# Attention's output projection as three rounded products of split operands

## The diff under test

Each operand of the projection is split into a part rounded to float32r and the rest: `wh`, `wl` once for `wo`, `ah`, `al` for each tile of `at`. ScalarE writes the rounded parts, VectorE subtracts them from the originals. Every float32 matmul becomes three float32r matmuls into the same bank: ah*wh, ah*wl, al*wh. The projection now waits for `al` in place of the load. ScalarE rounds tile t+1 ahead of the root of tile t, and VectorE makes the rest of tile t+1 ahead of `norm` of tile t. The semaphore `s_pr` starts two higher, and the waits on it move with it.

```diff
@@ -689,6 +689,10 @@
             wo = sb(st, "wo", [P, HG, HID])
             gw = sb(st, "gw", [P, KC, NE])
             at = sb(st, "at3", [P, 2, HG, P])
+            ah = sb(st, "ah3", [P, 2, HG, P], f32r)
+            al = sb(st, "al3", [P, 2, HG, P], f32r)
+            wh = sb(st, "woh", [P, HG, HID], f32r)
+            wl = sb(st, "wol", [P, HG, HID], f32r)
             xs = sb(st, "xs3", [P, 2, HID])
             xt = sb(st, "xt3", [P, 2, KC, P])
             y = sb(st, "y3", [P, 2, HID])
@@ -700,7 +704,8 @@
             s_w = sem(st, "s3_w")
             s_ld = [sem(st, f"s3_ld{r}") for r in range(2)]
             s_st = [sem(st, f"s3_st{r}") for r in range(2)]
-            s_pr, s_y = sem(st, "s3_pr"), sem(st, "s3_y")
+            s_pr, s_y, s_ah, s_al = sem(st, "s3_pr"), sem(st, "s3_y"), sem(st, "s3_ah"), sem(st, "s3_al")
+            s_wh, s_wl3 = sem(st, "s3_wh"), sem(st, "s3_wl")
             s_x1, s_tx, s_xc, s_g, s_gc = (sem(st, "s3_x1"), sem(st, "s3_tx"), sem(st, "s3_xc"), sem(st, "s3_g"),
                                            sem(st, "s3_gc"))
             s_ln, s_var, s_std = sem(st, "s3_ln"), sem(st, "s3_var"), sem(st, "s3_std")
@@ -739,11 +744,12 @@
             @block.tensor
             def _(pe):
                 def project(t, i, r):
-                    pe.wait_ge(s_ld[r], 32 * i + 32)
+                    pe.wait_ge(s_al, t + 1)
                     pe.wait_ge(s_y, t + 2)
                     for k in range(HG):
-                        mm = nc.tensor.matmul(psum[:, 1, :], at[:, r, k, :], wo[:, k, :],
-                                              start=(k == 0), stop=(k == HG - 1))
+                        for m, (a, b) in enumerate(((ah, wh), (ah, wl), (al, wh))):
+                            mm = nc.tensor.matmul(psum[:, 1, :], a[:, r, k, :], b[:, k, :],
+                                                  start=(k == 0 and m == 0), stop=(k == HG - 1 and m == 2))
                     mm.then_inc(s_pr, 1)
 
                 def turn_x1(t, r):
@@ -763,6 +769,7 @@
 
 
                 pe.wait_ge(s_w, 80)
+                pe.wait_ge(s_wl3, 1)
                 project(0, 0, 0)
                 project(1, 0, 1)
                 turn_x1(0, 0)
@@ -788,20 +795,38 @@
                     act.wait_ge(s_var, t + 1)
                     nc.scalar.activation(std[:, r:r + 1], mv[:, r, 1:2], ACT.Sqrt).then_inc(s_std, 1)
 
+                def round_attention(t, i, r):
+                    act.wait_ge(s_ld[r], 32 * i + 32)
+
+                    act.wait_ge(s_pr, t + 1)
+                    nc.scalar.activation(ah[:, r, :, :], at[:, r, :, :], ACT.Copy).then_inc(s_ah, 1)
+
                 act.sem_inc(s_xc, 1)
+                act.sem_inc(s_pr, 2)
+                act.wait_ge(s_w, 80)
+                nc.scalar.activation(wh[:, :, :], wo[:, :, :], ACT.Copy).then_inc(s_wh, 1)
+                round_attention(0, 0, 0)
+                round_attention(1, 0, 1)
                 root(0, 0)
+                round_attention(2, 1, 0)
                 root(1, 1)
                 copy_x1(0, 0)
-                with act.Fori(1, NT // 2) as i:
+                with act.Fori(1, NT // 2 - 1) as i:
                     for r in range(2):
+                        round_attention(2 * i + r + 1, i + r, 1 - r)
                         root(2 * i + r, r)
                         copy_x1(2 * i + r - 1, 1 - r)
+                for t in (NT - 2, NT - 1):
+                    if t == NT - 2:
+                        round_attention(NT - 1, NT // 2 - 1, 1)
+                    root(t, t % 2)
+                    copy_x1(t - 1, (t - 1) % 2)
                 copy_x1(NT - 1, 1)
 
             @block.vector
             def _(dve):
                 def norm(t, i, r):
-                    dve.wait_ge(s_pr, t + 1)
+                    dve.wait_ge(s_pr, t + 3)
 
                     nc.vector.tensor_tensor(y[:, r, :], psum[:, 1, :], xs[:, r, :], ALU.add).then_inc(s_y, 1)
                     dve.wait_ge(s_y, t + 3)
@@ -822,14 +847,31 @@
                     nc.vector.tensor_copy(logits[:, ds(t, 1), :].rearrange("p t e -> p (t e)"),
                                           psum[:, 3, 0:NE]).then_inc(s_gc, 1)
 
+                def rest_of_attention(t, r):
+                    dve.wait_ge(s_ah, t + 1)
+                    nc.vector.tensor_tensor(al[:, r, :, :], at[:, r, :, :], ah[:, r, :, :].bitcast(f32), ALU.subtract
+                                            ).then_inc(s_al, 1)
+
                 dve.sem_inc(s_y, 2)
                 dve.sem_inc(s_gc, 1)
+                dve.wait_ge(s_wh, 1)
+                nc.vector.tensor_tensor(wl[:, :, :], wo[:, :, :], wh[:, :, :].bitcast(f32), ALU.subtract
+                                        ).then_inc(s_wl3, 1)
+                rest_of_attention(0, 0)
+                rest_of_attention(1, 1)
                 norm(0, 0, 0)
+                rest_of_attention(2, 0)
                 norm(1, 0, 1)
-                with dve.Fori(1, NT // 2) as i:
+                with dve.Fori(1, NT // 2 - 1) as i:
                     for r in range(2):
+                        rest_of_attention(2 * i + r + 1, 1 - r)
                         norm(2 * i + r, i, r)
                         keep_logits(2 * i + r - 2)
+                for t in (NT - 2, NT - 1):
+                    if t == NT - 2:
+                        rest_of_attention(NT - 1, 1)
+                    norm(t, NT // 2 - 1, t % 2)
+                    keep_logits(t - 2)
                 keep_logits(NT - 2)
                 keep_logits(NT - 1)
 
```

## The computation

```python
def _L0_attn_ref(hidden_states, Wq, Wk, Wv, Wo):
    ...                                   # q, k (rope), v; causal softmax
    attn = jnp.einsum('bhqk,bokd->bhqd', probs, v)
    attn = attn.transpose(0, 2, 1, 3).reshape(b, t, HID)
    return attn @ Wo.T                    # the output projection, 512 x 512

x = L0_attn_hidden_states                 # (4, 2048, 512) float32
x = _layernorm(x + _L0_attn_ref(x, ...))
x = _layernorm(x + _L0_ffn_ref(x, ...))   # shared expert and 2 of 8 routed experts
```

## Where the time went without the edit

| | |
|---|---|
| time, median of 3 runs (lowest to highest) | 5170.39 us (5163.52 to 5171.06) |
| profiled execution, its time | 5173.09 us |
| its span in the trace | 5171.4 us |
| TensorE busy (PE) | 4500.9 us, 87% |
| VectorE busy (DVE) | 2634.6 us, 51% |
| ScalarE busy (ACT) | 1858.0 us, 36% |
| four float32 matmuls of the projection, L745, 512 instructions | 232.2 us |

### Its profile

How to read it: one execution, slowest core, us unless ns; L and a number is a source line. 1 busy time by engine, 2 the same in 40 slices (tenths; PEclk the granted TensorE clock), 3 DMA queues, 4 the chain that set the end, 5 groups by cost and what they waited for, 6 DMA issues and landing times. The chain is left out here.

```text
span 5171.4 us, 72477 instructions
## 1 busy us (share of the span) xinstructions
PE 4500.9 (87%) x23588; PEld 2952.7 (57%) x23589; DVE 2634.6 (51%) x4360; ACT 1858.0 (36%) x3446; POOL 1857.2 (36%) x1271
## 2 busy tenths in 40 slices
PE   6869999999999999999899688888999999998500
PEld 5654444444444444444355477776888878887500
DVE  4338877787768776877345522222222212221177
ACT  1215566556655665566511111111222222222100
POOL 0004566566756676566600161000111111111055
PEclk9879999999999999999999799999999999999755
DMA  4453122222223121211144422223111131112378
GB/s 165 167 153 77 59 69 64 73 75 65 71 63 83 59 77 53 73 59 54 57 163 168 166 77 78 79 79 116 57 61 57 61 142 57 61 57 101 155 256 268
DMA packets 253786, 500.74 MB, mean 97 GB/s; under 512 B 29533, under 2 KB 99038, under 8 KB 250926
## 3 DMA queue, kind: packets, MB, share of 16 engines
q1 hardware_dynamic: 200082, 340.75, 18.9%
q0 software_dynamic: 44320, 140.98, 10.3%
q10 hardware_dynamic: 9216, 16.78, 0.8%
HBM read 305.17 MB, written 192.72 MB: 96 GB/s over the span
## 5 line engine op out<-in xcount | busy, mean ns | idle before, releaser
L654 DVE TENSOR_REDUCE mparts<-psum 128x1 f32<-128x512 f32 (+2 forms) x2176 | 1372.2, 682 | 485.6 <-PE psum L538 296.1
L429 POOL TENSOR_TENSOR both<-probs 128x1024 f32<-128x1024 f32 x512 | 1224.6, 2413 | 784.7 <-ACT probs L604 721.9
L604 ACT ACTIVATE probs<-psum 128x512 f32<-128x512 f32 x2176 | 1183.2, 600 | 780.3 <-PE psum L512 627.2
L538 PE MATMUL psum<-ks,qs 96*128 96x512 f32 (+2 forms) x2816 | 1000.9, 395 | 43.4 <-DVE mparts L654 25.4
L869 PE MATMUL psum<-wbuf,e_xh 128*128 (+1 forms) x3200 | 945.6, 377 | 106.6 <-issue 103.7
L512 PE MATMUL psum<-qs,ks 97*128 97x512 f32 x2176 | 927.2, 429 | 22.3 <-DMA qs<-mrow 16.7
L538 PEld LDWEIGHTS psum<-ks,qs 96*128 96x128 f32 x2816 | 516.8, 195 | 584.7 <-DVE mparts L654 371.0
L869 PEld LDWEIGHTS psum<-wbuf,e_xh 128*128 128x128 f32 x3200 | 602.7, 191 | 184.6 <-issue 132.9
L869 PE MATMUL psum<-wbuf,e_xl 128*128 (+1 forms) x1600 | 592.0, 370 | 0.0
L553 PE MATMUL psum<-probs,vs 128*32 128x512 f32 x4352 | 587.8, 613 | 0.0
L1259 POOL COPY idx<-rlist 128x1 int32 x136 | 25.1, 184 | 1485.0 <-PE psum L860 1014.7
(11 more groups left out here) (158 smaller groups left out, 4168.9 us busy)
## 6 DMA issues: line engine op xcount, KB each, us to landing
wbuf<-w_dram SPq DMA_DIRECT2D x18, 2816.0 KB, 13.6
qs<-q_dram POOLq DMA_DIRECT2D x96, 512.0 KB, 6.8
r_dram<-y SPq DMA_DIRECT2D x136, 256.0 KB, 2.0
raw<-in_w_all SPq DMA_DIRECT2D x64, 396.0 KB, 4.2
w_dram<-whi SPq DMA_DIRECT2D x64, 396.0 KB, 2.4
w_dram<-wlo SPq DMA_DIRECT2D x64, 396.0 KB, 3.2
xt<-in_x_t POOLq DMA_DIRECT2D x16, 1024.0 KB, 7.2
q_dram<-qhi SPq DMA_DIRECT2D x64, 256.0 KB, 2.1
```

The costliest lines, as they stand in the source:

```text
L429: pool.tensor_tensor(both[:, k % 2, u:u + 2, :], probs[:, a % RING, u:u + 2, :], probs[:, b % RING, u:u + 2, :], ALU.add).then_inc(s_both, 1)
L538: mm = nc.tensor.matmul(psum[:, bank, i * w:(i + 1) * w], qs[r][0:SR, h + i, cols], ks[batch(g) % 2][0:SR, k:k + w], start=(i == 0 or not ...
L604: nc.scalar.activation(probs[:, p % RING, u, :], psum[:, score_bank(n), :], ACT.Exp, scale=SCALE).then_inc(s_ex, 1)
L654: nc.vector.reduce_max(mparts[:, g % MB, h:h + n, c], psum[:, max_bank(m), :].rearrange("p (h w) -> p h w", w=w), axis=AX.X).then_inc(s_re ...
```

## Expected

The prediction took a loop of waits through the next tile's loads to bound the stage at 6.0 us a tile: 5170 + 85 (80 loop, 5 weights) = 5255, plus 10 for the clock, 5265 us, range 5235 to 5315.

## Measured

Slower: a run takes 1.6% more time than it did.

| | before | after |
|---|---|---|
| time, median of 6 runs (lowest to highest) | 5168.3 us (5163.52 to 5172.48) | 5248.96 us (5239.85 to 5259.11) |
| ratio, 95% interval | | 1.0158 [1.0145, 1.0172] |
| span of the profiled execution | 5171.4 us | 5257.4 us |
| the stage, first load of at to first load of the routing | 2584.15 to 2899.77, 315.6 us | 2580.07 to 2981.4, 401.3 us |
| start of y, first to last of 64 | 2594.9 to 2892.0, 4.72 us a tile | 2594.3 to 2972.4, 6.00 us a tile |

The change made the kernel slower by 1.58%, 81 us between the medians; the two profiled executions lie 86.0 us apart in span. Nearly all of that is the growth of the stage, 85.7 us. 81.0 us of these lie between the first and the last y: (2972.4 - 2594.3) - (2892.0 - 2594.9).

A forecast was written before the change was run, and what follows sets the result against it.

The forecast's parts named there:

- a loop that the change closes: In the projection stage, y to next loads, rounding, subtraction, next y: 6.0 us a tile against 4.72, 80 us over 62 tiles.
- The terms of the sum: From y to next y: 1.63 us to second load's issue, 3.0 landing, 0.60 rounding, 0.69 subtraction, about 0.1 hand-overs.
- The weights' split: Ahead of the first tile, splitting wo on ScalarE, then VectorE, was to cost about 5 us more.
- The clock: TensorE in the stage: at the half level its 4.0 us a tile becomes about 8 and binds again; 10 us added.
- TensorE's saving: Projection products: four groups take 2.80 us against 3.60, up to 0.8 us less a tile, vanishing in waiting.
- The idle share: TensorE in the changed stage was to idle a third of each tile.
- The other side: Stage loads land early enough to hide: 51 us gained on 64 tiles, less 5 for weights, 5124 us; faster 0.06.

## Afterwards

### Why the prediction was right, and where it missed

**The cause of the slowdown** is a loop that the change closes: VectorE makes the low part of tile t+1 ahead of y of tile t (y is the sum of projection and input rows); that needs ScalarE's rounding, which needs both loads of tile t+1, which are issued only after y of tile t-1. The prediction named this loop and added it up from the trace of the kernel before to 6.0 us a tile. The changed kernel took 6.00 us a tile from y to y, where the kernel before took 4.72, and 81 us in all. Three runs bear it out. With the load of the attention tile issued one tile earlier, on a semaphore of its own, and all of the change's work kept, the kernel took 5128.83 us, below the kernel before (5163.85 us beside these runs). With y put ahead of the next tile's subtraction on VectorE it took 5164.34 us. With the float32 products put back inside the changed order it stayed at 5252.5 us, so the three products are not what costs the time.

**The terms of the sum** were 1.63 us from y to the issue of the second load, 3.0 to land, 0.60 to round, 0.69 to subtract and 0.1 for hand-overs, 6.02 us. A turn in the trace after has 1.62, 3.12, 0.66 and 0.61 us, 6.01 in all. The load is half of it. Rounding took 0.63 us and the next y started 0.61 us after the subtraction's start; these small misses cancel.

**The weights' split** was put at 5 us. In the trace after it took 4.2 us (2584.51 to 2588.74). Counted from the first load, the first y came 3.5 us later than before, and the end of the stage was 1.2 us longer.

**The clock was the step that missed.** The prediction added 10 us because TensorE, idle for part of each tile, might fall to the lower level and bind again. It did fall: the granted clock in the middle of the stage was 0.91 where it had been 1.00. But it did not lengthen the turn. Float32 products in the same order, at a clock of 0.99, also needed 6.00 us a tile, and in the changed kernel y waited for the products only at the first two tiles. TensorE's wait in each turn took the lower level up, which in no tile held for all twelve products. In one turn of the trace after, seven of them went at the lower level, 0.43 us apart in place of 0.23, and the twelve took 4.3 us in place of 2.9; the next y still came 6.00 us after the last (2770.29 to 2776.29), and TensorE then waited 0.23 us where 1.5 to 2.0 us were usual. Without this step the forecast would have been 5255 us in place of 5265; the median was 5248.96 us.

**TensorE's saving** was put at up to 0.8 us a tile. With the split parts made for two tiles only and used again for all others, so that the products bind, y followed y by 4.03 us in place of 4.72, so it is 0.69 us, some 43 us over the stage. The sum set 2.80 us for the products against a busy time of 3.60; from the first float32 matmul to the gate's first the trace before has 3.44 us, and the twelve products took 2.82. In the changed kernel none of it is seen, as forecast: TensorE waited for y instead. The idle share was put at a third; in one turn of the trace TensorE waited 1.71 of 6.01 us, and over the middle of the stage, with part of the products at the lower level, it was idle for a fifth.

**The other side** was told as 5124 us, 46 us below the kernel before, if the loads were early enough to hide. They are not in the changed kernel; with the attention tile's load one tile earlier it took 5128.83 us, 35 us below the kernel before beside it. In its profiled stage TensorE's saving was 44.2 us in place of 51 (0.70 us a tile), and the ends of the stage lost 5.2 us where 5 had been forecast; the few us left over are not traced.

The Trainium skill, "DMA: Bandwidth & Descriptors", section "Rules for kernel authors", advises to issue a DMA early and to wait on its semaphore late. The runs agree: with the load issued one tile earlier the changed kernel took 5128.83 us in place of 5248.96.

### What to carry to other kernels

Before an operand is prepared on other engines, follow the loop from the event that issues its load, through the load and the preparation, back to that event on the in-order engine; its length over the number of tiles that it spans bounds the pace, even if every engine has time to spare. Here putting the preparation ahead of the step that adds the input rows (y) made the loop one tile long, 6.0 us; putting it behind made the loop two tiles long, 4.67 us a tile; issuing the load when its buffer comes free, not when the tile is done, opened it, 4.01 us. A faster product was worth nothing here as long as that loop was longer than TensorE's own work.

### What the runs showed of the hardware

Three rounded products of 512 columns, 0.23 us apart at the full clock, replace one float32 matmul, which the trace before shows as two instructions 0.43 us apart, 0.86 us. Splitting both operands in two and multiplying three times was faster on TensorE than one float32 matmul: the four of a tile took 3.44 us and the twelve products 2.82.

TensorE's clock has two levels here. In TensorE's rows of the changed kernel, after it had waited 1.99 us for y, the products went at the lower level and came back within the tile:

```profile
2771.03 0.79 PE L751 MATMUL psum<-woh,ah 128*128 128x512 f32 x1 [1.99 <-DVE y L831]
2771.62 0.63 PE L751 MATMUL psum<-wol,ah 128*128 128x512 f32 x1
2772.04 0.63 PE L751 MATMUL psum<-woh,al 128*128 128x512 f32 x1
...
2774.43 0.40 PE L751 MATMUL psum<-woh,al 128*128 128x512 f32 x1
2774.66 0.39 PE L751 MATMUL psum<-woh,ah 128*128 128x512 f32 x1
```

They start 0.42 to 0.43 us apart at the lower level (1.2 GHz) and 0.23 us at the higher (2.4 GHz). The Trainium skill, "TensorE: Matmul & The Clock Gate", section "Wait — 56ns, not 53.3ns?", gives 426.7 and 215.7 ns for 512 columns; the trace agrees at the lower level and shows some 14 ns more at the higher. The length of the one wait does not tell whether the clock falls: in this stage it fell after waits of 1.99 us and of 1.63 us, and not after one of 1.87 us.
